# Cross-attention, product with the values: one matmul of 64 columns for the key block that two heads share

## The chip, the cores and the metric

The program runs on one core of a Trainium2 chip. Its time is device microseconds for one launch; lower is better. A profiled execution comes with it, in which every instruction of every engine has a start and a duration. Engines are called as in the profile: PE (TensorE's matmuls), PEld (its weight loads), DVE (VectorE), ACT (ScalarE), POOL (GpSimd), SP (SyncE), and SPq for the queue in which SyncE issues its transfers.

## The reference, cut to what matters

```python
B, S, C, HEADS, HD = 8, 512, 640, 20, 32          # x: 8 batches of 512 tokens
q = heads(x @ to_q_w)                             # 20 heads of 32
k, v = heads(ctx @ to_k_w), heads(ctx @ to_v_w)   # ctx: 77 keys of 1024
p = softmax(q @ k.T / sqrt(HD))                   # 512 x 77 for each head
out = merge(p @ v) @ to_out_w + to_out_b + x
```

The reference names further key sets behind the 77 text keys; the context given has 77 keys, so they are empty.

## The kernel before, in words

All matmuls but the product with the values are done in split precision: each operand is kept as a high and a low part, and three matmuls (`PASSES`) make one product. The work behind the setup is cut into 40 units: a unit `u` is one batch `b = u // 5` and one group `g = u % 5` of 4 heads. TensorE's program is written out by hand. For each unit it issues `attend(u)`, the product of unit `u` with the values (L690), then half of the scores of unit `u + 2` (L671), the query projection of unit `u + 3` (L641, 15 matmuls), the other half of the scores, and an output projection of an earlier unit (L641 again, 15 matmuls). Each engine has such a list of its own, and semaphores join them.

The product with the values is in plain float32. VectorE transposes the probabilities in blocks of 32x32, so that the 32 partitions of a quarter `q` hold 32 keys of 128 tokens. Two heads, `e = 0` and `e = 1`, lie side by side in 154 columns: keys 0 to 31, 32 to 63 and 64 to 76 of the first, and in the same block of 32 as those last 13 keys, the first 19 of the second; then its keys 19 to 50 and 51 to 76. So each pair of heads has five blocks of 32, and the third belongs to both. For each head the program takes three blocks, and in the shared block the rows of the other head are zeros in the values' buffer `vq_s`. A matmul there has 32 rows, 32 columns of weights (values) and 128 moving columns, and it takes a tile of 32x32 of the array, at row `32 * q` and column `32 * h`. `attend` runs over the block `i` in the outermost loop, then over the quarter `q`, then over the head `h`: three rounds of 16 matmuls, each round over all 16 tiles. The first opens the sum in `psum`, the third closes it.

The values' buffer is filled by SyncE from a scratch in memory, `v_scratch`, in which a key's row holds the ten first heads of the pairs and then the ten second ones. `load_values(b, q)` (L252) issues six loads for one quarter of one batch, of 32, 32 and 13 rows for the first heads and 19, 32 and 26 rows for the second ones, each row 320 numbers in a piece. SyncE issues all transfers of the program, in an order written by hand: batch 0's values while the setup runs, batch 1's in units 2 and 3 (twelve loads in each), just ahead of the five loads of the output weights (L315) in unit 4, and from batch 2 on one quarter a unit. The key loads (L233) of a unit come behind them. ScalarE takes the output weights in `wo_hi` (L444), with the next queries queued behind it (L428); VectorE and TensorE wait for those.

Of the kernel before, what the change touches and what calls it, by code (L numbers as in the profile page):

```python
# [4 lines left out]
F32 = mybir.dt.float32  # L5
# [5 lines left out]
P = 128  # L11
B, S, C = 8, 512, 640
CA, KEYS = 1024, 77
HEADS, HD = 20, 32
# [12 lines left out]
Q4 = P // 32  # L27
# [4 lines left out]
SBANK, QBANK, OBANK, VBANK = 0, 2, 3, 4  # L32
# [4 lines left out]
PCOLS = TT * TCOLS  # L37
PSTEP = BANK // 2

BLOCKS = (((0, 32, 0), (0, 32, 32), (0, 13, 64)), ((13, 19, 0), (0, 32, 19), (0, 26, 51)))  # L40

A, BB = 0, 1
PART = ((0, 384), (384, 256))
# [9 lines left out]
def cross_attention(nc, xT, ctxT, wq, wk, wv, wo, bias, outT, v_scratch):  # L53
# [5 lines left out]
    v_rows = v_scratch.rearrange("k (b e c) -> (k b) e c", b=B, e=2)  # L59
# [6 lines left out]
    with stack:  # L66
# [3 lines left out]
        def sem(name):  # L70
            return stack.enter_context(nc.semaphore(name))


        ctx_n, wk_n, w_n, x_n = 2 * KC * CTX, 2 * KC * C, 2 * G * C, 2 * G * S
        wva_n, wvb_n = (2 * KC * n for _, n in PART)
        vq_n, kd_n = 2 * 6 * (C // 2), 2 * G * GK
        wvb_at = ctx_n
# [4 lines left out]
        k_at = q_at + 4 * S  # L82
        arena = sbuf("arena", [P, k_at + vq_n + kd_n], F32R)

        def part(start, n, pattern, **sizes):
            return arena[:, start:start + n].rearrange(pattern, **sizes)
# [16 lines left out]
        wo_s = part(x_n, w_n, "p (s k n) -> p s k n", s=2, k=G)  # L103
        assert x_n <= wva_n and x_n + w_n <= wva_at and 2 * x_n <= wk_n

        vq_s = part(k_at, vq_n, "p (b e i n) -> p b e i n", b=2, e=2, i=3)
        kd_s = part(k_at + vq_n, kd_n, "p (g s n) -> p g s n", g=G, s=2)
        assert k_n <= vq_n and k_n <= (KC - 1) * C

# [3 lines left out]
        pT = work[:, 2 * PCOLS:3 * PCOLS].rearrange("p (t n) -> p t n", t=TT)  # L113
# [15 lines left out]
        psum = stack.enter_context(nc.psum_tensor("psum", [P, 8, BANK], F32))  # L129
# [9 lines left out]
        vq_in = [sem(f"vq_in{i}") for i in range(2)]  # L139
# [69 lines left out]
        def _(sp):  # L209
# [37 lines left out]

            def load_values(b, q):
                for e in range(2):
                    for i, (row, count, key) in enumerate(BLOCKS[e]):  # L250
                        at = b * KEYS + key
                        sp.dma_start(vq_s[32 * q + row:32 * q + row + count, b % 2, e, i, :].bitcast(F32),  # L252
                                     v_rows[at:at + count, e, :]).then_inc(vq_in[b % 2], 16)

            def load_residual(j):
                src = xT_t[j % G][:, (j // G) * S:(j // G + 1) * S]
                sp.dma_start(tile(j), src).then_inc(late_in[j - LATE] if j >= LATE else resid_in[j % RSLOTS], 16)
# [20 lines left out]
            for q in range(Q4):  # L278
                load_values(0, q)
# [10 lines left out]
            for u in range(UNITS - 1):  # L290
                b, g = u // G, u % G
# [5 lines left out]
                if b == 0 and g >= 2:  # L297
                    if g == 2:
                        wait_v_stored(2)
                        wait_v_stored(6)  # L300
                    for q in ((0, 1), (2, 3), ())[g - 2]:
                        load_values(1, q)
                elif 1 <= b < B - 1 and g < Q4:
                    if g == 0:
                        sp.wait_ge(pv_ready, u)
                        if b == 1:
                            for n in range(7, 10):
                                wait_v_stored(n)
                    load_values(b + 1, g)
# [22 lines left out]
            for m in range(G - 1):  # L332
                j = LATE + m
# [62 lines left out]
        def _(act):  # L396
            def split_hi(n):
                _, _, places = loads[n]
                act.wait_ge(stage_in[n % STAGES], 16 * (n // STAGES + 1))
                for at, dst in places:  # L400
                    cols = dst.shape[-1]
                    done = nc.scalar.activation(dst[:, HI, :], stage[:, n % STAGES, at:at + cols], ACT.Copy)  # L402
                done.then_inc(hi_done, 1)
# [87 lines left out]
        def _(dve):  # L491
# [3 lines left out]
            def split_lo(n):  # L495
                _, _, places = loads[n]
                dve.wait_ge(hi_done, n + 1)
                for at, dst in places:
                    cols = dst.shape[-1]
                    done = lo(dst[:, LO, :], stage[:, n % STAGES, at:at + cols], dst[:, HI, :])  # L500
                done.then_inc(lo_done, 1)
# [96 lines left out]
        def _(pe):  # L598
# [76 lines left out]
            def attend(u):  # L675
                b, g = u // G, u % G
                if g == 0:
                    pe.wait_ge(vq_in[b % 2], 16 * 24 * (b // 2 + 1))
                if u >= 1:
                    pe.wait_ge(al_done, u)  # L680
                else:
                    pe.wait_ge(v_moved, 5)
                pe.wait_ge(tr_done, 2 * (u + 1))
                for i in range(3):
                    for q in range(Q4):
                        rows = slice(32 * q, 32 * q + 32)
                        for h in range(GH):
                            e, pair = h % 2, h // 2
                            j, m = 5 * pair + 2 * e + i, 2 * g + pair
                            done = nc.tensor.matmul(psum[h * HD:(h + 1) * HD, VBANK + q, 0:P],  # L690
                                                    vq_s[rows, b % 2, e, i, m * HD:(m + 1) * HD].bitcast(F32),
                                                    pT[rows, :, 32 * j:32 * j + 32], start=i == 0, stop=i == 2)
                done.then_inc(pv_ready, 1)

            def output(j, bank):
# [45 lines left out]
            for u in range(UNITS - 1):  # L741
                attend(u)
                if unit(u + 2):
                    scores(u + 2, 0)
                if unit(u + 3):
                    queries(u + 3)
                if u - G >= 0 and not unit(u + 3) and unit(u + 2):
                    output(u - G, OBANK)
                if unit(u + 2):
                    scores(u + 2, 1)  # L750
                for n in V_IN.get(u, ()):
                    values(n)
                if u - G >= 0 and (unit(u + 3) or not unit(u + 2)):
                    output(u - G, OBANK)
            output(LATE - 1, QBANK)
            last_output(0, range(0, G - 1))
            last_output(1, range(0, G - 1))
            attend(UNITS - 1)
            last_output(2, range(0, G - 1))
            for n in range(3):  # L760
# [34 lines left out]
```

## Time and profile before

| | us |
|---|---|
| median of 3 runs | 499.52 (499.29 to 500.72) |
| the profiled execution | 497.77 |
| its span, first to last instruction | 496.0 |
| PE busy in the span | 482.7 (97%) |
| PEld busy | 410.7 (83%) |
| DVE busy | 373.3 (75%) |
| ACT busy | 159.8 (32%) |
| POOL busy | 163.5 (33%) |

The profiled execution's time is that of the launch, and its span stands inside it; the runs without a profile are what is compared at the end. An engine is busy while one of its instructions runs, and waiting or issuing a transfer is not counted. Matmuls overlap in the array, so a row's start says when one is begun, and the step from start to start what it costs when they follow each other.

### The profile page before, as it was taken

To read this page: it belongs to the slowest core of one execution; us is meant where nothing else is said; L and a number is where in the kernel's file an instruction comes from. 1 tells how busy PE (TensorE), PEld (TensorE's weight loads), DVE (VectorE), ACT (ScalarE), POOL (GpSimd) and SP (SyncE) were. 2 spreads that over 40 slices of the span, in tenths; PEclk is the share of its full clock that TensorE was granted. 3 is DMA by queue.
4 is the path that set the end of the run, shared out by engine and by line. 5 is a ranking of instruction groups with operands and counts; after the bars stand their busy time and mean duration, and the time that the engine had idled before them with its cause. 6 is when DMAs were issued, how large, how long until landed. Compare 5 with 4: busy or idle time off the path is not lost.

```text
span 496.0 us, 13788 instructions
## 1 busy us (share of the span) xinstructions
PE 482.7 (97%) x6033; PEld 410.7 (83%) x6033; DVE 373.3 (75%) x575; ACT 159.8 (32%) x263; POOL 163.5 (33%) x147
## 2 busy tenths in 40 slices
PE   7999999999599999999999999999999999999797
PEld 7999998888488888878888788888888888888686
DVE  5864355888687888878888888888888888878713
ACT  6854123343433233233233233333232232222100
POOL 2081013543643343334433343333433331212100
PEclk9999999999799999999999999999999999999999
DMA  8999212234523344332343244323342333111332
GB/s 292 352 305 361 70 47 80 67 84 120 190 86 92 91 111 125 93 92 92 106 127 92 75 123 124 96 77 104 112 124 77 92 102 90 45 44 56 95 130 106
DMA packets 46341, 58.84 MB, mean 119 GB/s; under 512 B 16458, under 2 KB 26666, under 8 KB 46250
## 3 DMA queue, kind: packets, MB, share of 16 engines
q1 hardware_dynamic: 46282, 57.97, 37.8%
q8 instruction: 47, 0.77, 0.7%
q14 instruction: 12, 0.10, 0.1%
HBM read 42.72 MB, written 16.86 MB: 120 GB/s over the span
## 4 chain that ended last, share of the span: by engine, by line
PE 87%; SPq 4%; DVE 4%; DMA 3%; ACT 1%; issue 1%; POOL 0%; DVEq 0%; ACTq 0%
PE psum L641 52%; PE psum L671 13%; PE psum L690 10%; PE psum L611 6%; PE psum L629 5%; SPq L252 2%; DMA work<-wk 1%; DMA arena<-wo_scratch 1%; SPq L233 1%; DVE work L518 1%; DVE arena L493 1%; DVE smax L516 1%; DVE ssum L524 1%; SPq L227 1%; ACT work L424 1%
## 5 line engine op out<-in xcount | busy, mean ns | idle before, releaser
L641 PE MATMUL psum<-arena 128*128 128x512 f32 (+1 forms) x1215 | 287.5, 389 | 2.8 <-DVE io L555 2.8
L641 PEld LDWEIGHTS psum<-arena 128*128 128x128 f32 x1215 | 223.5, 189 | 45.9 <-DVE io L555 3.0
L368 POOL TENSOR_TENSOR work<-work,ssum 128x616 f32<-128x616 f32 x80 | 97.6, 1220 | 241.8 <-DVE ssum L526 241.8
L424 ACT ACTIVATE work<-work 128x616 f32<-128x616 f32 x80 | 57.7, 721 | 173.5 <-DVE work L518 173.5
L524 DVE TENSOR_REDUCE ssum<-work 128x8 f32<-128x616 f32 x80 | 63.6, 795 | 36.3 <-ACT work L424 35.0
L671 PE MATMUL psum<-arena 128*128 128x308 f32 x480 | 85.7, 314 | 5.3 <-DVE work L518 5.2
L671 PEld LDWEIGHTS psum<-arena 128*128 128x128 f32 x480 | 72.9, 190 | 16.3 <-issue 12.9
L535 DVE STREAM_TRANSPOSE work<-work 128x640 f32<-128x640 f32 x80 | 67.0, 838 | 17.9 <-PE psum L690 17.9
L493 DVE TENSOR_TENSOR arena<-psum,arena 128x512 fp32r<-128x512 f32 (+1 forms) x90 | 57.8, 649 | 28.8 <-ACT arena L428 19.9
L516 DVE TENSOR_REDUCE smax<-psum 128x8 f32<-128x616 f32 x80 | 62.9, 787 | 8.4 <-PE psum L671 8.4
L518 DVE TENSOR_TENSOR work<-psum,smax 128x616 f32<-128x616 f32 x80 | 64.0, 800 | 2.7
L690 PE MATMUL psum<-work,arena 32*32 32x128 f32 x3840 | 59.4, 278 | 0.0
L690 PEld LDWEIGHTS psum<-work,arena 32*32 32x32 f32 x3840 | 44.7, 103 | 16.8 <-issue 12.4
L374 POOL TENSOR_TENSOR arena<-xstage,arena 128x512 fp32r<-128x512 f32 x35 | 45.1, 1291 | 28.6 <-ACT arena L440 28.6
L432 ACT ACTIVATE arena<-psum 128x512 fp32r<-128x512 f32 x40 | 23.9, 599 | 85.4 <-PE psum L690 85.4
L629 PE MATMUL psum<-arena 128*128 128x384 f32 (+3 forms) x240 | 36.6, 309 | 0.0
L493 DVE TENSOR_TENSOR arena<-work,arena 128x640 fp32r<-128x640 f32 (+4 forms) x42 | 27.4, 701 | 11.9 <-ACT arena L402 11.5
L611 PE MATMUL psum<-arena 128*128 128x308 f32 x240 | 34.7, 305 | 1.5 <-DVE arena L493 1.4
L611 PEld LDWEIGHTS psum<-arena 128*128 128x128 f32 x240 | 34.0, 188 | 2.2 <-DVE arena L493 1.7
L629 PEld LDWEIGHTS psum<-arena 128*128 128x128 f32 (+1 forms) x240 | 35.4, 184 | 0.3
L428 ACT ACTIVATE arena<-psum 128x512 fp32r<-128x512 f32 x40 | 23.9, 598 | 27.7 <-PE psum L641 27.7
L555 DVE SCALAR_TENSOR_TENSOR io<-psum,bias_sb,io 128x512 f32<-128x512 f32 x35 | 25.0, 714 | 4.4 <-PE psum L641 4.4
(22 smaller groups left out, 110.1 us busy)
## 6 DMA issues: line engine op xcount, KB each, us to landing
xstage<-xT SPq DMA_DIRECT2D x37, 256.0 KB, 4.0
io<-xT SPq DMA_DIRECT2D x35, 256.0 KB, 4.0
outT<-io SPq DMA_DIRECT2D x35, 256.0 KB, 2.9
arena<-v_scratch SPq DMA_DIRECT2D x96, 40.0 KB
k_scratch<-arena SPq DMA_DIRECT2D x4, 770.0 KB, 6.8
arena<-k_scratch SPq DMA_DIRECT2D x140, 19.2 KB, 2.1
work<-wk SPq DMA_DIRECT2D x8, 320.0 KB, 4.8
work<-wv SPq DMA_DIRECT2D x8, 320.0 KB, 5.2
```

The lines of the kernel that those rows point to most:

```text
L368: nc.gpsimd.tensor_tensor(p, p, rows8(ssum, i).unsqueeze(3).broadcast_to([P, TT, 2, KEYS]), ALU.mult).then_inc(norm_done, 1)
L424: nc.scalar.activation(p, p, ACT.Exp, scale=SCALE).then_inc(exp_done, 1)
L493: return nc.vector.tensor_tensor(dst_lo, whole, dst_hi.bitcast(F32), ALU.subtract)
L516: nc.vector.reduce_max(top, s, AXIS_X).then_inc(max_done, 1)
L518: nc.vector.tensor_tensor(p, s, top.unsqueeze(3).broadcast_to([P, TT, 2, KEYS]), ALU.subtract).then_inc(sub_done, 1)
L524: nc.vector.reduce_sum(rows, heads(half_prob(u, i)), AXIS_X).then_inc(sum_done, 1)
L535: nc.vector.transpose(pT[:, i * 2:(i + 1) * 2, :].rearrange("p t n -> p (t n)"), half_prob(u, i)).then_inc(tr_done, 1)
L611: last = nc.tensor.matmul(psum[:, k_banks[group][m], 0:HALF], wk_s[:, a, k, m * P:(m + 1) * P], ctx_s[:, c, k, group * HALF:(group + 1) * ...
L629: last = nc.tensor.matmul(psum[0:count, bank, 0:PART[h][1]], ctx_s[:, a, k, at:at + count], wv_s[h][:, c, k, :], start=k == 0 and i == 0, ...
L641: last = nc.tensor.matmul(psum[:, bank, cols], w[:, a, k, m * P:(m + 1) * P], moving[:, c, k, cols], start=(k == 0 and i == 0), stop=(k == ...
L671: last = nc.tensor.matmul(out, q_s[:, u % 2, a, t * P:(t + 1) * P], kd_s[:, g, c, :], start=n == 0, stop=n == 2)
L690: done = nc.tensor.matmul(psum[h * HD:(h + 1) * HD, VBANK + q, 0:P], vq_s[rows, b % 2, e, i, m * HD:(m + 1) * HD].bitcast(F32), pT[rows, : ...
```

## The change

For the shared block the values of both heads lie side by side, as 64 columns: `v_shared` has for each pair of heads 32 numbers of the first and 32 of the second, with rows 0 to 12 filled for the one and rows 13 to 31 for the other, and zeros elsewhere. One matmul of 32 rows and 64 columns for each quarter and each pair, 8 in all, opens the sum for both heads. The other two blocks of each head stay as they were, 32 matmuls in two rounds. The values' loads stay six for a quarter; in the two for the shared block a row of 320 numbers goes to ten places of 32.

```diff
-BLOCKS = (((0, 32, 0), (0, 32, 32), (0, 13, 64)), ((13, 19, 0), (0, 32, 19), (0, 26, 51)))
+ALONE = (((32, 0), (32, 32)), ((32, 19), (26, 51)))
+SHARED = ((0, 13, 64), (13, 19, 0))
+V_LOADS = 6
...
-        vq_s = part(k_at, vq_n, "p (b e i n) -> p b e i n", b=2, e=2, i=3)
+        v_alone = part(k_at, 8 * (C // 2), "p (b e i n) -> p b e i n", b=2, e=2, i=2)
+        v_shared = part(k_at + 8 * (C // 2), 2 * C, "p (b m e d) -> p b m e d", b=2, e=2, d=HD)
...
             def load_values(b, q):
                 for e in range(2):
-                    for i, (row, count, key) in enumerate(BLOCKS[e]):
+                    for i, (count, key) in enumerate(ALONE[e]):
                         at = b * KEYS + key
-                        sp.dma_start(vq_s[32 * q + row:32 * q + row + count, b % 2, e, i, :].bitcast(F32),
+                        sp.dma_start(v_alone[32 * q:32 * q + count, b % 2, e, i, :].bitcast(F32),
                                      v_rows[at:at + count, e, :]).then_inc(vq_in[b % 2], 16)
+                    row, count, key = SHARED[e]
+                    at = b * KEYS + key
+                    sp.dma_start(v_shared[32 * q + row:32 * q + row + count, b % 2, :, e, :].bitcast(F32),
+                                 v_rows[at:at + count, e, :].rearrange("k (m d) -> k m d", d=HD)
+                                 ).then_inc(vq_in[b % 2], 16)
...
-                for i in range(3):
+                for q in range(Q4):
+                    rows = slice(32 * q, 32 * q + 32)
+                    for pair in range(2):
+                        at = 32 * (5 * pair + 2)
+                        nc.tensor.matmul(psum[pair * 2 * HD:(pair + 1) * 2 * HD, VBANK + q, 0:P],
+                                         v_shared[rows, b % 2, 2 * g + pair, :, :].rearrange("p e d -> p (e d)"
+                                                                                             ).bitcast(F32),
+                                         pT[rows, :, at:at + 32], start=True, stop=False)
+
+                for i in range(2):
                     for q in range(Q4):
                         rows = slice(32 * q, 32 * q + 32)
                         for h in range(GH):
                             e, pair = h % 2, h // 2
-                            j, m = 5 * pair + 2 * e + i, 2 * g + pair
+                            j, m = 5 * pair + 3 * e + i, 2 * g + pair
                             done = nc.tensor.matmul(psum[h * HD:(h + 1) * HD, VBANK + q, 0:P],
-                                                    vq_s[rows, b % 2, e, i, m * HD:(m + 1) * HD].bitcast(F32),
-                                                    pT[rows, :, 32 * j:32 * j + 32], start=i == 0, stop=i == 2)
+                                                    v_alone[rows, b % 2, e, i, m * HD:(m + 1) * HD].bitcast(F32),
+                                                    pT[rows, :, 32 * j:32 * j + 32], start=False, stop=i == 1)
```

On TensorE, around the product with the values of a unit in the steady part (L641 is the projections, L671 the scores, L690 the product with the values), the program before reads so; a row is a line, an operation, the tile that it writes and reads, and the size of what it writes.

```order
L641 MATMUL psum<-arena 128x512 x15
L671 MATMUL psum<-arena 128x2x154 x6
L641 MATMUL psum<-arena 128x512 x15
L690 MATMUL psum<-work,arena 32x128 x48
L671 MATMUL psum<-arena 128x2x154 x6
L641 MATMUL psum<-arena 128x512 x15
```

In the changed program the same place reads so, where L650 is the projections, L680 the scores, L698 the shared block and L709 the other two.

```order
L650 MATMUL psum<-arena 128x512 x15
L680 MATMUL psum<-arena 128x2x154 x6
L650 MATMUL psum<-arena 128x512 x15
L698 MATMUL psum<-work,arena 64x128 x8
L709 MATMUL psum<-work,arena 32x128 x32
L680 MATMUL psum<-arena 128x2x154 x6
L650 MATMUL psum<-arena 128x512 x15
```

Of 48 matmuls that write 32 partitions, 8 that write 64 and 32 that write 32 are left, and nothing around them moved.

On SyncE, from a quarter of batch 1's values (L252, of unit 3) to the loads of the output weights (L315), with the keys (L233), the store of values (L241) and a tile of x (L227) between them, the program before reads so.

```order
L252 DMA arena<-v_scratch 32x320 x2
L252 DMA arena<-v_scratch 13x320
L252 DMA arena<-v_scratch 19x320
L252 DMA arena<-v_scratch 32x320
L252 DMA arena<-v_scratch 26x320
L233 DMA arena<-k_scratch 32x2x77 x4
L241 DMA v_scratch<-io 208x1x128
L227 DMA xstage<-xT 128x512
L315 DMA arena<-wo_scratch 128x640 x5
```

In the changed program (L256 the blocks of one head, L260 the shared one, L237 the keys, L245 the store, L231 x, L324 the output weights) it reads so.

```order
L256 DMA arena<-v_scratch 32x320 x2
L260 DMA arena<-v_scratch 13x10x32
L256 DMA arena<-v_scratch 32x320
L256 DMA arena<-v_scratch 26x320
L260 DMA arena<-v_scratch 19x10x32
L237 DMA arena<-k_scratch 32x2x77 x4
L245 DMA v_scratch<-io 208x1x128
L231 DMA xstage<-xT 128x512
L324 DMA arena<-wo_scratch 128x640 x5
```

The number of loads and their place stay; the two of the shared block write ten pieces of 32 numbers in each row, and the one of 19 rows is now the last of the six.

## Rows read from the trace of the kernel before

**Rows 1.** The page: busy time of PE and others; the chain that ended last.

```profile
PE 482.7 (97%) x6033; PEld 410.7 (83%) x6033; DVE 373.3 (75%) x575; ACT 159.8 (32%) x263; POOL 163.5 (33%) x147
...
PE 87%; SPq 4%; DVE 4%; DMA 3%; ACT 1%; issue 1%; POOL 0%; DVEq 0%; ACTq 0%
PE psum L641 52%; PE psum L671 13%; PE psum L690 10%; PE psum L611 6%; PE psum L629 5%; SPq L252 2%; DMA work<-wk 1%; DMA arena<-wo_scratch 1%; SPq L233 1%; DVE work L518 1%; DVE arena L493 1%; DVE smax L516 1%; DVE ssum L524 1%; SPq L227 1%; ACT work L424 1%
```

**Rows 2.** Timeline of PE, 249 to 266 us: start, length, engine, line, operands.

```profile
249.62 3.58 PE L641 MATMUL psum<-arena 128*128 128x512 f32 x15
253.13 1.49 PE L690 MATMUL psum<-work,arena 32*32 32x128 f32 x96
254.55 1.12 PE L671 MATMUL psum<-arena 128*128 128x308 f32 x6
255.51 3.59 PE L641 MATMUL psum<-arena 128*128 128x512 f32 x15
258.94 1.02 PE L671 MATMUL psum<-arena 128*128 128x308 f32 x6
```

**Rows 3.** Windows, L690 on PE: window, length, busy (records begun), clock, DMA, GB/s.

```profile
253.13:253.24 0.11, 0.11 (x16) 1.00 0.37 67
253.13:253.45 0.32, 0.32 (x32) 1.00 0.23 45
253.13:253.57 0.44, 0.44 (x34) 1.00 0.17 33
253.13:253.88 0.75, 0.75 (x61) 1.00 0.10 19
253.13:254.00 0.87, 0.87 (x68) 1.00 0.09 17
```

**Rows 4.** Timeline of SyncE's queue, 99 to 125 us.

```profile
100.88 5.96 SPq L252 DMA_DIRECT2D arena<-v_scratch  x12
106.88 2.47 SPq L233 DMA_DIRECT2D arena<-k_scratch  x4
...
111.61 4.78 SPq L252 DMA_DIRECT2D arena<-v_scratch  x12
...
120.84 2.26 SPq L315 DMA_DIRECT2D arena<-wo_scratch  x5
```

**Rows 5.** Chain that ended last, 100 to 127 us: loads of 32, 13, 19 rows.

```profile
102.54 0.42 SPq L252
...
103.00 0.40 SPq L252
...
103.45 0.24 SPq L252
...
121.25 5.30 DMA arena<-wo_scratch
```

**Rows 6.** Timelines of ACT and PE at the stall; idle time ahead in brackets.

```profile
125.75 1.56 ACT L444 ACTIVATE arena<-arena 128x640 fp32r<-128x640 f32 x2 [2.62 <-DMA arena<-wo_scratch]
...
130.94 1.88 PE L671 MATMUL psum<-arena 128*128 128x308 f32 x6 [5.01 <-DVE work L518]
```

**Rows 7.** The page, weight loads: busy us, mean ns of one, idle before.

```profile
L641 PEld LDWEIGHTS psum<-arena 128*128 128x128 f32 x1215 | 223.5, 189 | 45.9 <-DVE io L555 3.0
...
L690 PEld LDWEIGHTS psum<-work,arena 32*32 32x32 f32 x3840 | 44.7, 103 | 16.8 <-issue 12.4
```

**Rows 8.** Line L233, the key loads: duration on SyncE's queue, ns, min/median/max.

```profile
L233 SPq DMA_DIRECT2D arena<-k_scratch x140: 544/594/1497, 62.6 to 414.3; - x140
```

**Rows 9.** Waits of SyncE's queue, whole span, then 131 to 480: us, times, longest.

```profile
SPq L261 <- DVE io L555: 99.7, 35, 9.4
...
SPq L241 <- ACT io L417: 16.0, 7, 7.9
...
SPq L233 <- PE psum L671: 49.6, 28, 6.8
```

More of the change, by code:

```diff
@@ L677, in attend @@
                 if g == 0:
-                    pe.wait_ge(vq_in[b % 2], 16 * 24 * (b // 2 + 1))
+                    pe.wait_ge(vq_in[b % 2], 16 * V_LOADS * Q4 * (b // 2 + 1))
                 if u >= 1:
```

## The prediction, made before the change was run

> **What bounds the kernel now.** The first view is the page: its shares show TensorE busy for 97% of the span, and the chain that ended last lies on it for 87%, with 10% of the chain in the values' product at L690, while SyncE's queue holds 4% [rows 1]. So a nanosecond saved or added in the values' product counts nearly once for each unit, and SyncE has one place in which it, and not TensorE, sets the pace. The second view is TensorE's timeline in the steady part [rows 2]: a unit is L641, L690, L671, L641, L671 without a gap, about 10 us, and L690 takes 254.55 - 253.13 = 1.42 us of it. The third view cuts one such product into windows [rows 3]. Each float32 matmul stands there as two records, so 48 matmuls are 96. The first 16 records start within 0.11 us, one every 0.007 us; by 253.45 there are 32. Then comes a pause: 2 records in the next 0.12 us, and a second such pause between 253.88 and 254.00 with 7. The pauses mark where a round of 16 ends and the next begins. The first round thus takes 253.45 - 253.13 = 0.32 us, the second 253.88 - 253.45 = 0.43.
>
> The last view is the chain between 100 and 127 us, where it runs through SyncE. Twenty-four value loads are issued there in 5.96 and 4.78 us, back to back with the key loads, and the five loads of the output weights stand behind them at 120.84 [rows 4]. They land 5.30 us later [rows 5], ScalarE waits 2.62 us for them, and TensorE stands still for 5.01 us until 130.94 [rows 6]. What SyncE loses in those 24 loads, TensorE loses there, one to one.
>
> **The change, part by part.** Removed from each unit: one round of 16 matmuls of 32 columns, 32 records. Added: 8 matmuls of 64 columns, 16 records. Unchanged: two rounds of 16. I count 34 units, those behind the stall; the six products before it end under a stall whose end SyncE sets.
>
> First round. Eight matmuls fewer, at the pace at which the first round starts its passes: 8 x 0.007 = -0.06 us [rows 3]. Their weights are wider. A load of 32 columns takes 0.103 us and one of 128 takes 0.189 [rows 7], so on a line between the two 64 columns take 0.132: +0.03 us, once, since the second pass waits for its own load. The bounds: nothing, if the loads hide each other; and the whole round saved to the pace of the later ones, 0.43 / 16 = 0.027 each, -0.21 us, if the product is bound by how many matmuls are handed over.
>
> A new seam. The rounds are now of two shapes, 32x64 and 32x32. No row shows this seam. The nearest is the one into the product from the whole array: 15 matmuls of L641 take 258.94 - 255.51 = 3.43 us to the next start when L671 follows, and 253.13 - 249.62 = 3.51 when L690 follows [rows 2]. That is +0.08 us for a change of shape, and I take it. The bounds: nothing, if the two shapes count as one, and 0.08. The Trainium skill, page "TensorEngine Tiling (Array Packing)", section "Key Properties", speaks against the change: it says that switching the tiling mode, not only the tile, drains TensorE. The trace agrees at the seam it has. By that rule the sum keeps this 0.08; without it the sum would be 34 x 0.08 = 2.7 us lower.
>
> The second round. In the trace the round right behind a change of shape is the fast one, 0.32 us against 0.43 [rows 3]. Behind the new seam stands the second round. By the row it is nearest to it should start as the first does now, with everything ahead of it finished and its matmuls queued: -0.11 us. The bounds are -0.11 and nothing, if the first round is fast because the product's beginning had 3.5 us of L641 in which to be queued.
>
> The third round and the way out to L671 are the same instructions as before: nothing. Sum for a unit: -0.06 + 0.03 + 0.08 - 0.11 = -0.06 us, for 34 units -2.0 us.
>
> The loads of the shared block. Their number stays, two in each quarter of a batch. Each row of 320 numbers now goes to ten places of 32 numbers, so a load of 13 rows is 130 pieces and one of 19 rows 190. In the chain the two took 0.40 and 0.24 us to issue [rows 5]. The nearest row is a load of two dimensions, the keys' with 32 rows of 2 pieces: 0.594 us [rows 8]. I take that for both: 2 x 0.594 - 0.64 = +0.55 us in each quarter. In the stretch that TensorE waits for lie four quarters: +2.2 us. The bounds: nothing, if a second dimension costs only the keys; and a price by pieces, 0.594 / 64 = 0.0093 us each, so 1.21 + 1.76 - 0.64 = +2.3 us a quarter, +9.3 us in the stretch.
>
> Elsewhere these loads are covered. The first batch's four quarters, issued by 62 us, stand ahead of a wait of SyncE's queue for ScalarE's moves of the values of up to 7.9 us [rows 9]; without that cover it would be another +2.2. From the third batch on, SyncE waits 99.7 us over 35 units at its stores, 2.8 us each, and 49.6 us over 28 at the keys [rows 9], so 0.55 us more a unit, and even 2.3, goes into waits. If that cover were gone, the next late things would be the store of a tile and the residual behind it, loaded two units ahead of use.
>
> No wait is added: the same 24 loads are counted, and TensorE waits for them at the head of a batch as before. The buffers take the same room; the other engines have the same instructions.
>
> Sum: -2.0 + 2.2 = +0.2 us. The profiled execution took 497.77 us, its span 496.0; with the sum it would take 498.0. The median of the runs is 1.75 us above the profiled one, so I forecast **499.7 us**. About 0.3% (1.5 us) is what a measurement of this kernel can tell from no change, so the forecast is no change: two effects of some 2 us against each other.
>
> **The rivals.**
> 1. The matmuls' number sets the product's time. For it: the later rounds' pace of 0.027 us a matmul is four times that of the first, so something hands them over slowly. Against it: the first round's pace, and the pauses, which come once a round and not once a matmul. Without a seam it gives 8 x 0.027 x 34 = -7.3, with the loads' 2.2 it is -5.1: 494.4 us. With the seam paid it is (-0.21 + 0.08) x 34 + 2.2 = -2.2: 497.3. Faster.
> 2. The seam is paid and the second round stays slow. For it: the second and third round are both slow now, though all their operands are ready. Against it: the only round behind a seam is fast. It gives (-0.06 + 0.03 + 0.08) x 34 = +1.7, with the loads +3.9: 503.4 us. Slower.
> 3. Short pieces cost SyncE by their number. The place is the stretch from 100 to 121 us, the price 9.3 us there; it decides from 1.0 us a quarter on, as 4 x 1.0 - 2.0 is above 1.5. For it: the keys' loads, with 64 pieces, issue in 0.594 us and a one-dimensional load of 32 rows in 0.42 [rows 5, 8]. Against it: with two dimensions or ten, it is still one instruction. It gives -2.0 + 9.3 = +7.3: 506.8 us, and a TensorE stall near 12 us in place of 5.01. Slower.
>
> **How the numbers follow.** Forecast 0.37, with its own range 498.0 to 502.0: 0.25 of it within 0.3%, 0.08 slower, since its loads can cost more than two dimensions do, and 0.04 faster. Rival 1 has 0.25, 0.24 of it faster and 0.01 within; rival 2 0.20 and rival 3 0.18, all slower. So faster 0.28, within 0.3% 0.26, slower 0.46. The range runs from 495.0, leaving out rival 1's lower end, to 506.0, leaving out the upper part of rival 3: about 2 in 10 outside.
>
> **What would show it.** In the profile after, the product should take about 1.36 us from its first matmul to L671's in a steady unit, with the first 16 matmuls of 32x32 started within some 0.15 us. A product of 1.2 us means rival 1; 1.47 or more, rival 2. The two loads of a quarter should take about 0.6 us each on SyncE, and TensorE's stall near 130 us about 7.2 us; at 1.2 us and more a load it is rival 3. The forecast is wrong if the product gets longer than 1.42 us, or if the stall grows by more than 4 us.

## The result, and the profile after

The changed kernel takes 503.57 us (median of 8 runs, 501.22 to 504.45), the one before 499.55 (8 runs on the same chip, 498.20 to 500.72): a ratio of 1.0073 with an interval of 1.0051 to 1.0095. It is slower by 0.7%. The forecast was 499.7 and no change; 503.57 lies in the range, on the side that was given 0.46. The profiled execution took 504.03 us, its span 502.2, which is 6.2 more than before.

The page of the changed kernel, as in [rows 1]: TensorE's busy time went up, though 640 fewer of its records are issued.

```profile
PE 486.1 (97%) x5393; PEld 408.1 (81%) x5393; DVE 373.5 (74%) x575; ACT 159.7 (32%) x263; POOL 163.4 (33%) x147
...
PE psum L650 54%; PE psum L680 15%; PE psum L709 7%; PE psum L638 6%; PE psum L620 6%; PE psum L698 3%; DMA work<-wk 1%; DMA arena<-wo_scratch 1%; DVE arena L502 1%; DVE work L527 1%; DVE smax L525 1%; DMA xstage<-xT 1%; DVE ssum L533 0%; ACT work L433 0%; SPq L237 0%
```

**The product.** TensorE's timeline in the steady part, as in [rows 2]; L698 is the shared block, L709 the two rounds of 16, L680 the scores.

```profile
253.17 3.58 PE L650 MATMUL psum<-arena 128*128 128x512 f32 x15
256.68 0.47 PE L698 MATMUL psum<-work,arena 32*64 32x128 f32 x16
257.08 1.07 PE L709 MATMUL psum<-work,arena 32*32 32x128 f32 x64
258.08 1.13 PE L680 MATMUL psum<-arena 128*128 128x308 f32 x6
```

The product takes 258.08 - 256.68 = 1.40 us, against 1.42 before. Over the steady units the means are 1.403 and 1.415, so 0.012 us are gained in a unit. Windows over the same product, first of L698 alone, then of L709 alone (the columns of [rows 3]):

```profile
256.68:256.78 0.10, 0.10 (x8) 1.00 0.32 72
256.68:256.90 0.22, 0.22 (x16) 1.00 0.35 69
```

```profile
256.68:257.09 0.41, 0.01 (x1) 1.00 0.22 42
256.68:257.40 0.72, 0.32 (x32) 1.00 0.12 24
256.68:257.41 0.73, 0.33 (x33) 1.00 0.12 24
256.68:257.52 0.84, 0.44 (x34) 1.00 0.10 21
```

The first round of the kernel before, by windows of the same kind:

```profile
253.13:253.37 0.24, 0.24 (x32) 1.00 0.30 58
253.13:253.46 0.33, 0.33 (x33) 1.00 0.23 44
```

The 16 records of the shared round are all begun by 256.90, and none follows until 257.08. By the starts of the single records this pause at the seam is 0.197 us long, where the first round before ended in one of 0.085. The shared round with its seam takes 257.08 - 256.68 = 0.40 us, where the first round before took 0.32. The second round, 32 records, is now as quick as the first was: its successor, record 33, starts 0.32 us behind its first and record 34 0.43, as in the first round before; the second round there took 0.43. What follows takes 258.08 - 257.40 = 0.68 us, before 0.66. These lengths are the same in all steady units to within 0.002 us.

**SyncE.** Its queue from 102 us to the loads of the output weights, as in [rows 4] (L256 values of one head, L260 of the shared block, L237 keys, L324 output weights).

```profile
102.16 0.79 SPq L256 DMA_DIRECT2D arena<-v_scratch  x2
102.99 0.26 SPq L260 DMA_DIRECT2D arena<-v_scratch  x1
103.29 2.98 SPq L256 DMA_DIRECT2D arena<-v_scratch  x2
106.31 0.40 SPq L260 DMA_DIRECT2D arena<-v_scratch  x1
...
107.59 0.26 SPq L260 DMA_DIRECT2D arena<-v_scratch  x1
107.89 3.36 SPq L237 DMA_DIRECT2D arena<-k_scratch  x4
...
114.82 0.26 SPq L260 DMA_DIRECT2D arena<-v_scratch  x1
115.12 1.98 SPq L256 DMA_DIRECT2D arena<-v_scratch  x2
...
118.41 0.26 SPq L260 DMA_DIRECT2D arena<-v_scratch  x1
118.71 3.54 SPq L237 DMA_DIRECT2D arena<-k_scratch  x4
...
123.89 3.32 SPq L324 DMA_DIRECT2D arena<-wo_scratch  x5
```

The loads of the shared block are not what got longer: 0.40 us for 13 rows and 0.26 for 19, against 0.40 and 0.24 [rows 5]. What got longer stands right behind the load of 19 rows, four times: two loads of values take 2.98 and 1.98 us where two take 0.79 elsewhere, four loads of keys 3.36 and 3.54 where they took 2.47 [rows 4]. In sum SyncE stands about 1 us longer at five transfers of this stretch (the pair of 2.98 holds two of them), before at two. The output weights are issued at 123.89 in place of 120.84 [rows 4], 3.05 us later.

**The stall and what is behind it.** The chain from the output weights, then TensorE's timeline at the stall and at a later pause.

```profile
124.30 5.11 DMA arena<-wo_scratch
```

```profile
133.80 1.88 PE L680 MATMUL psum<-arena 128*128 128x308 f32 x6 [7.96 <-DVE work L527]
135.48 5.17 PE L650 MATMUL psum<-arena 128*128 128x512 f32 x15
...
470.94 15.23 PE L650 MATMUL psum<-arena 128*128 128x512 f32 x54 [2.76 <-DVE io L564]
```

In the kernel before the first of these three rows is in [rows 6], with a wait of 5.01; the other two read there:

```profile
132.62 4.55 PE L641 MATMUL psum<-arena 128*128 128x512 f32 x15
...
467.35 12.56 PE L641 MATMUL psum<-arena 128*128 128x512 f32 x54 [2.75 <-DVE io L555]
```

The transfer takes about as long as before (5.11 and 5.30 [rows 5]), and the stall grew by 7.96 - 5.01 = 2.95 us. The same 15 matmuls behind it take 0.62 us more, and the same 54 behind the pause at the end 2.67 more. The granted clock tells why: the third column from the end of the windows is its mean, 1.00 for 2.4 GHz and 0.50 for 1.2. Changed kernel first, then before:

```profile
134.00:144.90 10.90, 10.90 (x47) 0.78 0.09 17
471.00:486.10 15.10, 15.10 (x55) 0.81 0.48 156
```

```profile
131.00:141.40 10.40, 10.40 (x44) 0.82 0.07 18
467.00:480.00 13.00, 12.65 (x75) 1.00 0.55 182
```

Behind the first stall part of the stretch runs at 1.2 GHz in both kernels: worked out from these means, 2 x 0.22 x 10.9 = 4.8 us of it in the changed one and 2 x 0.18 x 10.4 = 3.7 in the one before, and 1.1 us more at half the clock is 0.55 us lost. Behind the pause of 2.75 us near 467 it fell in the profiled execution of the changed kernel and not in that of the one before. For these two executions the sum is 2.95 + 0.62 + 2.67 - 0.4 for the product, 5.8 of the 6.2 us; 0.4 are not traced. How much of it is the change's is the question of the experiments.

### The profile page after: what moved, and what is told of

The parts are those of the page before. It is cut to its first block, busy times and chain, and to the rows that moved or that the text cites. A ratio compares the mean times of both kernels' runs of the same rounds, so it can differ in the third digit from the quotient of the medians.

```text
span 502.2 us, 12508 instructions
## 1 busy us (share of the span) xinstructions
PE 486.1 (97%) x5393; PEld 408.1 (81%) x5393; DVE 373.5 (74%) x575; ACT 159.7 (32%) x263; POOL 163.4 (33%) x147
## 4 chain that ended last, share of the span: by engine, by line
PE 91%; DVE 3%; DMA 3%; ACT 1%; SPq 1%; issue 0%; POOL 0%; DVEq 0%; ACTq 0%
PE psum L650 54%; PE psum L680 15%; PE psum L709 7%; PE psum L638 6%; PE psum L620 6%; PE psum L698 3%; DMA work<-wk 1%; DMA arena<-wo_scratch 1%; DVE arena L502 1%; DVE work L527 1%; DVE smax L525 1%; DMA xstage<-xT 1%; DVE ssum L533 0%; ACT work L433 0%; SPq L237 0%
## 5 line engine op out<-in xcount | busy, mean ns | idle before, releaser
L650 PE MATMUL psum<-arena 128*128 128x512 f32 (+1 forms) x1215 | 291.1, 392 | 2.8 <-DVE io L564 2.8
L650 PEld LDWEIGHTS psum<-arena 128*128 128x128 f32 x1215 | 225.8, 191 | 47.1 <-DVE io L564 3.0
L680 PE MATMUL psum<-arena 128*128 128x308 f32 x480 | 85.9, 315 | 8.3 <-DVE work L527 8.2
L680 PEld LDWEIGHTS psum<-arena 128*128 128x128 f32 x480 | 73.1, 190 | 19.3 <-issue 15.8
L709 PE MATMUL psum<-work,arena 32*32 32x128 f32 x2560 | 42.7, 278 | 0.0
L709 PEld LDWEIGHTS psum<-work,arena 32*32 32x32 f32 x2560 | 30.3, 103 | 8.6 <-issue 6.9
```

The costliest lines, as they stand in the source:

```text
L650: last = nc.tensor.matmul(psum[:, bank, cols], w[:, a, k, m * P:(m + 1) * P], moving[:, c, k, cols], start=(k == 0 and i == 0), stop=(k == ...
L680: last = nc.tensor.matmul(out, q_s[:, u % 2, a, t * P:(t + 1) * P], kd_s[:, g, c, :], start=n == 0, stop=n == 2)
```

## The experiments

Two theories were set against each other first. L: the loss is SyncE's, by the shared block's loads in the stretch that ends in the stall. K: what differs beyond that is TensorE's clock, above all the half clock at the end, which comes and goes from run to run in both kernels.

### E1: the loads alone

The buffers and loads of the changed kernel with the three rounds of 16 matmuls of 32 columns:

```diff
...
-                for i in range(2):
+                for i in range(3):
...
+                            if i == 2 - 2 * e:
+                                w = v_shared[rows, b % 2, m, e, :]
+                            else:
+                                w = v_alone[rows, b % 2, e, i - e, m * HD:(m + 1) * HD]
```

> The changed loads with the product of before: 48 matmuls of 32x32, which read the shared block's 32 columns from the new place. Theory L (the lost time is SyncE's: behind each load of 190 pieces the next transfer waits some 1.1 us, so the output weights are issued about 3 us later): the weights are issued near 124 us, TensorE stands still for about 8.0 us there as in the changed kernel, the product takes 1.415 us, and the time is 503 to 504.5 us. Rival P (the lost time comes from the product's new shape): a stall of 5.0 us and 499.5 us.

505.48 us (503.02 to 507.06, 6 runs), ratio 1.0112 [1.0071, 1.0152]. The output weights are issued at 124.91, and:

```profile
135.71 1.88 PE L680 MATMUL psum<-arena 128*128 128x308 f32 x6 [9.58 <-DVE work L527]
```

The product takes 1.417 us, as before. So the loads alone make the loss. The stall is larger than expected, and the time 6.0 us above the kernel before, more than the 4.0 of the changed kernel: SyncE's queue has one wait more in this profile, at its first two loads of values (2.09 us), with no load of 19 rows just ahead of it.

### E2: the product alone

The matmuls of the changed kernel, with the shared block's rows loaded in one piece of 320 numbers as before, so that the values of the shared block stand at wrong places:

```diff
...
-                    sp.dma_start(v_shared[32 * q + row:32 * q + row + count, b % 2, :, e, :].bitcast(F32),
-                                 v_rows[at:at + count, e, :].rearrange("k (m d) -> k m d", d=HD)
-                                 ).then_inc(vq_in[b % 2], 16)
+                    sp.dma_start(v_shared[32 * q + row:32 * q + row + count, b % 2, e, :].bitcast(F32),
+                                 v_rows[at:at + count, e, :]).then_inc(vq_in[b % 2], 16)
...
```

> The changed product with loads as before, rows of 320 numbers in one piece; the shared block's weights then stand at wrong places, so the output differs. Theory L: a stall of 5.0 us, the product at 1.40 us from its first matmul to L680's, and with 34 units of -0.012 us a time of 499.1 us. Rival P: 503 us with a stall of 5.0.

499.78 us (497.21 to 501.46, 12 runs), ratio 1.0005 [0.9981, 1.0030]: no change. The output weights are issued at 120.84, as in the kernel before, the product takes 1.403 us, and the stall is no longer than there:

```profile
129.91 1.88 PE L679 MATMUL psum<-arena 128*128 128x308 f32 x6 [4.13 <-DVE work L526]
```

It is 0.88 us shorter than in the kernel before, with the output weights issued at the same time; by so much can two profiles differ here without a cause in the loads.

### E3: 19 rows as 16 and 3

```diff
-SHARED = ((0, 13, 64), (13, 19, 0))
-V_LOADS = 6
+SHARED = (((0, 13, 64),), ((13, 16, 0), (29, 3, 16)))
+V_LOADS = 7
...
```

> The changed kernel, with the load of 19 rows issued as one of 16 and one of 3 rows. Theory E (SyncE waits because the 190 pieces of 19 rows stand in one DMA engine's line, as 19 has no divisor up to 16 but 1; 16 rows are spread over 16 engines): the waits of 1.1 us behind these loads go, four more loads cost 4 x 0.3 = 1.2 us, the stall is 5.0 to 6.2 us and the time 499 to 501 us. Rival N (it is the number of pieces, 320 a quarter, whichever engine takes them): the waits stay, the stall is 8 to 9 us and the time 503.5 to 505 us.

501.13 us (498.07 to 502.58, 12 runs), ratio 1.0030 [1.0004, 1.0056]. SyncE's queue, pairs for the 19 rows and what follows them, and the waits that are left:

```profile
104.95 1.79 SPq L256 DMA_DIRECT2D arena<-v_scratch  x2
...
113.58 0.70 SPq L260 DMA_DIRECT2D arena<-v_scratch  x2
114.32 1.51 SPq L256 DMA_DIRECT2D arena<-v_scratch  x2
...
117.15 0.70 SPq L260 DMA_DIRECT2D arena<-v_scratch  x2
117.89 2.47 SPq L237 DMA_DIRECT2D arena<-k_scratch  x4
...
121.99 2.27 SPq L324 DMA_DIRECT2D arena<-wo_scratch  x5
```

Two waits are left, as many as in the kernel before: at 104.95, and at 114.32, the one that still stands right behind a pair. The other three pairs are followed by none. The four pairs themselves take 0.70 us each where the single loads took 0.26, which is 1.8 us more in all. The output weights come 1.15 us later than before, and the stall is 6.80. The keys at 117.89 start 0.8 us earlier than those at 118.71 in the changed kernel and don't wait, so what held those back was not TensorE's scores, for which they wait by semaphore.

### E11 and E12: 17 and 2, 18 and 1

E3 leaves two ways open: that 190 pieces in one load are too many where 160 are not, or that 19 rows are a bad number. The same edit with other cuts tells them apart, as the larger number of pieces stands with the better number of rows.

```diff
-SHARED = (((0, 13, 64),), ((13, 16, 0), (29, 3, 16)))
+SHARED = (((0, 13, 64),), ((13, 17, 0), (30, 2, 17)))
```

> The changed kernel with the load of 19 rows cut into 17 and 2: the larger one has 170 pieces. Leaves nothing out. What decides here is where SyncE stands for 1 us more in a transfer, in the stretch from 100 us to the loads of the output weights, which holds five such waits in the changed kernel, four of them right behind the load of 19 rows. Theory of the rows' number (a load whose rows divide badly goes by one line; the Trainium skill, page DMA: Bandwidth & Descriptors, the part on how many engines a DMA uses, says so of 17 as of 19): four waits or so stay behind the pair, and the output weights are issued at 124.5 us or later, with the four more loads. Theory of the pieces' number in one load (160 wait for nothing, 190 do): 170 stand near 160, so fewer waits, two or three in all, and less than in a cut of 18 and 1.

> The same with a cut into 18 and 1: the larger one has 180 pieces, more than the 170 of the other cut. Leaves nothing out. Theory of the rows' number: 18 rows divide into 9 lines, so the waits go as they did in the cut of 16 and 3, two in all, and the output weights are issued near 122.0 us. Theory of the pieces' number in one load: 180 pieces wait more than 170, so at least as many waits as in the cut of 17 and 2, and the output weights issued no earlier than there.

One run each, 506.76 us for 17 and 2, 500.58 for 18 and 1, beside 499.64 for the kernel before. The queue of E11, one of its pairs:

```profile
103.16 1.59 SPq L260 DMA_DIRECT2D arena<-v_scratch  x2
...
126.52 2.26 SPq L324 DMA_DIRECT2D arena<-wo_scratch  x5
```

And of E12, whose last row holds a wait inside the loads of the output weights:

```profile
103.20 1.13 SPq L260 DMA_DIRECT2D arena<-v_scratch  x2
...
123.59 3.68 SPq L324 DMA_DIRECT2D arena<-wo_scratch  x5
```

A pair takes 1.6 us with 170 pieces in 17 rows, 1.1 with 180 in 18, 0.70 with 160 in 16. In E11 it is the load of 2 rows that stands, 1.3 us each time, right behind the 17 rows. The number of pieces falls as a cause, on one profile of each with four pairs in it. The number of rows stands, but not in full: E12 was expected to have the output weights out near 122.0 and had them at 123.59, as each of its four pairs takes 0.4 us more than E3's. Whether that is a rest of the wait or the price of a row loaded by itself is open.

The DMA packets in the traces show what the number of rows does to the pieces, which are the only packets of 128 bytes in this stretch. In the changed kernel the 190 pieces of a load of 19 rows start one behind the other, most of them 9 ns apart, and take 1.8 to 2.0 us from the first to the last. The 190 of 17 and 2 rows in E11 go the same way, in 1.7 to 1.8 us. The 190 of 16 and 3 rows in E3 go several at a time and are through in 0.4 to 0.6 us, and so do the 180 of 18 rows in E12, in 0.3 to 0.5. So the pieces of 19 and of 17 rows form one line, those of 16 and of 18 do not. Why SyncE then stands at the transfer behind it is not shown. The Trainium skill, page "DMA: Bandwidth & Descriptors", section "Why a DMA increments its semaphore by 16 and not by 1", says that a transfer issued by SyncE is spread over as many engines, at most 16, as divide the slowest dimension on both sides. By that rule 19 and 17 rows go to one engine, 18 to nine, 16 to sixteen, in the order that the pairs show. The packets agree with one line for 19 and 17 rows and several for 18 and 16; no record here names the engine of a piece.

### E4 and E5: the output weights issued by ScalarE

Both kernels, changed (E4) and before (E5), with the five loads and the two semaphore waits ahead of them taken out of SyncE's list, and the loads put into ScalarE's list of unit 3:

```diff
...
+                if u == WO_UNIT - 1:
+                    act.wait_ge(wo_copied, 16)
+                    for k in range(G):
+                        nc.scalar.dma_start(wo_s[:, LO, k, :].bitcast(F32), wo_rows[k]).then_inc(wo_in[k], 16)
```

> The changed kernel, with the five loads of the output weights issued by ScalarE, behind its last move of the values, in place of SyncE. Theory L: they are issued near 119 us, whatever SyncE does; the stall near 130 us falls to 2 to 4 us, and the time to 496 to 499 us. Rival P: the stall falls by the same, but the product keeps its loss, so the time stays 4 us above that of before with the same edit.

> The kernel before, with the five loads of the output weights issued by ScalarE behind its last move of the values. If the loss of the changed kernel is SyncE's alone, the same edit takes its kernel and the one before near each other: the weights are issued near 118 us, the stall near 130 us falls from 5.0 to 2 to 3 us, the time is 495 to 498 us, and 0 to 2 us below the changed kernel with that edit, since its first batch-1 product need not wait for the values. If the product's shape cost something too, it would be 4 us below.

E4: 498.06 us (496.41 to 500.63, 12 runs), ratio 0.9974 [0.9950, 0.9997]. E5: 498.52 (496.77 to 500.85, 12 runs), 0.9984 [0.9961, 1.0008]. With SyncE's queue out of the way the two cannot be told apart. TensorE in E4, then TensorE and VectorE in E5:

```profile
126.48 0.48 PE L698 MATMUL psum<-work,arena 32*64 32x128 f32 x16 [1.91 <-DMA arena<-v_scratch]
...
130.38 1.88 PE L680 MATMUL psum<-arena 128*128 128x308 f32 x6 [2.43 <-DVE work L527]
```

```profile
130.04 1.88 PE L671 MATMUL psum<-arena 128*128 128x308 f32 x6 [4.38 <-DVE work L518]
```

```profile
126.19 2.15 DVE L493 TENSOR_TENSOR arena<-arena 128x640 fp32r<-128x640 f32 x1
```

The stall of E5 was expected at 2 to 3 us and stayed at 4.38, though the loads went out 3 us earlier, from 117.5 on: behind them stand the split of the output weights on ScalarE and this subtraction of 2.15 us on VectorE, ahead of the softmax for which TensorE waits. Later loads cost TensorE nearly their whole delay, earlier ones bring almost nothing. In E4 the late values themselves appear as a wait of 1.91 us, and the two waits together, 4.34, are E5's one.

### E6: the pause at the end filled

The kernel before with twelve matmuls into a free bank, which nobody reads, where TensorE pauses near 465 us:

```diff
+                if u == UNITS - 2:
+                    pe.wait_ge(ql_done, UNITS)
+                    for _ in range(12):
+                        nc.tensor.matmul(psum[:, QBANK, :], wq_s[:, HI, 0, 0:P], x_s[(B - 1) % 2][:, HI, 0, :],
+                                         start=True, stop=True)
```

> The kernel before, with 12 matmuls of 128x512 whose result nobody reads, put behind the last but one product with the values, where TensorE stands still for 2.75 us near 465 us. Theory K (in some executions the clock falls to half behind this pause, for 6.83 us in the profile of the changed kernel, and that is what makes the times of one kernel spread over 4 us): the pause is filled, the granted clock stays at 0.993 or above in all runs, none of them lies above 499 us, the median is near 497.4. Rival: the spread comes from elsewhere (transfers, the start): times spread as before, median 499.5 us or later by what the 12 matmuls overrun the pause.

497.29 us (496.19 to 499.15, 12 runs), ratio 0.9963 [0.9938, 0.9988]: below the medians of both kernels, with a granted clock of 0.993 or 0.997 in every run.

```profile
464.30 3.02 PE L746 MATMUL psum<-arena 128*128 128x512 f32 x12
467.15 12.50 PE L641 MATMUL psum<-arena 128*128 128x512 f32 x54
```

The 54 matmuls take 12.50 us. In the 29 runs of the kernel before beside E1 to E4, the 16 with a granted clock of 0.993 or more took 496.8 to 499.7 us, the 13 below 499.5 to 501.8. So K holds for the spread of a kernel's runs, some 2.5 us, and the kernel before has a low clock in many runs too, so it needs no change to come. Whether the change makes it come oftener was not tested, but the counts lean that way: of all 75 runs of the kernel before beside the experiments 31 have a granted clock of 0.993 or more, of the eight of the changed kernel none, and the longer stall alone does not keep a run below that, as the run of E12, with a stall of 7.76 us, has 0.993.

### E7 and E8: the seam and the shared round

E7 replaces the eight matmuls of 64 columns by eight of 32, for the first head of a pair alone; the second head's part of the shared block is left out. E8 leaves the shared block out altogether. One run each.

```diff
...
-                        nc.tensor.matmul(psum[pair * 2 * HD:(pair + 1) * 2 * HD, VBANK + q, 0:P],
-                                         v_shared[rows, b % 2, 2 * g + pair, :, :].rearrange("p e d -> p (e d)"
-                                                                                             ).bitcast(F32),
+                        nc.tensor.matmul(psum[pair * 2 * HD:pair * 2 * HD + HD, VBANK + q, 0:P],
+                                         v_shared[rows, b % 2, 2 * g + pair, 0, :].bitcast(F32),
...
-                                                    pT[rows, :, 32 * j:32 * j + 32], start=False, stop=i == 1)
+                                                    pT[rows, :, 32 * j:32 * j + 32], start=i == 0 and e == 1, stop=i == 1)
```

> The changed kernel, whose shared round has 8 matmuls of 32 columns in place of 64: the first heads' part alone, the second heads' part of the shared block is left out. All rounds are of one shape. If the step of 0.197 us from the last matmul of the shared round to the first of the next is the price of the change of shape, that step falls to about 0.08 us, and the product from 1.403 to 1.25 to 1.30 us. If it is the price of 64 columns or of 8 matmuls in a round, the step stays near 0.2 us and the product near 1.40.

> The changed kernel without the shared round: the shared block is left out of the sum, 32 matmuls in two rounds are left. The shared round costs what the product gets shorter by. If rounds go at 0.32 us for the first and 0.48 for one behind it, with 0.2 us to the scores, the product takes about 1.0 us, so the shared round with its seam costs 0.40 us, and the whole round of 16 in the kernel before, 1.415 - 1.0 = 0.41 us: the two are worth the same. If the shared round is half of a round, the product takes 1.2 us.

500.35 and 490.31 us. A steady product in E7, from its first row to the scores, then in E8:

```profile
255.58 0.34 PE L698 MATMUL psum<-work,arena 32*32 32x128 f32 x8
255.64 0.33 PE L708 MATMUL psum<-work,arena 32*32 32x128 f32 x4
255.71 0.31 PE L698 MATMUL psum<-work,arena 32*32 32x128 f32 x8
255.77 1.16 PE L708 MATMUL psum<-work,arena 32*32 32x128 f32 x60
256.86 1.13 PE L680 MATMUL psum<-arena 128*128 128x308 f32 x6
```

```profile
252.95 1.07 PE L700 MATMUL psum<-work,arena 32*32 32x128 f32 x64
253.95 1.11 PE L680 MATMUL psum<-arena 128*128 128x308 f32 x6
```

E7's product takes 1.283 us, E8's 0.999 (means over the steady units). E7 differs in more than the seam: the second heads open a sum of their own in the next round, and matmuls of that round (L708) start at 255.64, between the passes of the shared one (L698 again at 255.71). So 1.403 - 1.283 = 0.12 us is the price of the seam, of the wider weights and of the lost overlap together. The seam by itself is read from the pauses above, 0.197 - 0.085 = 0.11 us. The shared block costs 1.403 - 0.999 = 0.40 us as 8 matmuls of 64 columns and 1.415 - 0.999 = 0.42 as 16 of 32. The two rounds behind the seam run as they do by themselves: 0.404 + 0.999 = 1.403. E8's stall is 10.5 us: with six shorter products ahead of it TensorE stands there from 124.1 us on, 1.75 earlier than in the changed kernel, and the stall ends 0.8 later.

### E9 and E10: both covers

The kernel before (E9) and the changed one with the cut of 16 and 3 (E10), each with the edits of E4 and of E6.

> The kernel before with both covers: the output weights issued by ScalarE, and twelve matmuls that nobody reads in TensorE's pause near 465 us. Leaves nothing out. If the loads' place and the half clock at the end are two separate losses, their gains add: each alone took 1.2 and 2.2 us, so about 496 us, with a stall of TensorE near 130 us of 4.3 to 4.4 us and every granted clock at 0.993 or above. If the half clock behind the first stall brings more of it at the end, the gains overlap and it stays at 497.3.

> The changed kernel with the 19 rows in loads of 16 and 3, the output weights issued by ScalarE, and the same twelve matmuls in the pause near 465 us. Leaves nothing out. With SyncE's loss out of the way and the clock at 0.993 or above, only the product is left of the change: 34 times 0.012 us, so 0.4 us less than the kernel before with the same two edits, which is no difference that can be told (within 0.3%). If the changed product also costs something that the product's own length does not show, it is slower than that one by more than 0.3%.

E9: 497.88 us (497.15 to 498.36, 12 runs), ratio 0.9974 [0.9957, 0.9990]. E10: 497.39 (496.37 to 498.57, 12 runs), 0.9968 [0.9950, 0.9986]. All clocks are at 0.993 or more. The stall of E9 is 4.13 us.

E9 is no faster than E6, so the gains of E5 and E6 do not add; E5's interval reaches 1.0008, and its 1.2 us may be none. E10 is 0.49 us below E9, which is the size expected of the product, but less than can be told from nothing. E6, E9 and E10 lie below the medians of both kernels, by what is not part of the change.

## Why the prediction was wrong where it was, point by point

**The first round, the seam, the wider weights.** Forecast -0.06, +0.08 and +0.03, so 0.37 us for the first round with its seam; measured 0.40. Without the seam it went as forecast: the second pass starts 0.160 us behind the first in place of 0.133, and the last record of the round 0.207 in place of 0.233, so -0.03 for -0.06 and +0.03. A load of 64 columns takes 0.130 us in the profile after, 0.132 was put on the line between two rows. The seam is the term that was mis-sized: 0.197 - 0.085 = 0.11 us in place of 0.08. The Trainium skill, page "TensorEngine Tiling (Array Packing)", section "Key Properties", says that a change of the tiling mode drains TensorE. The pause of 0.197 us at this seam agrees with it.

**The second round.** Forecast -0.11, as fast as the first round had been, with its first 16 records begun within 0.15 us. Both held: 0.32 us in place of 0.43, and 0.14.

**The third round and the way out.** Forecast nothing; measured 0.68 us in place of 0.66, so +0.02. The sum for a unit is -0.03 + 0.11 - 0.11 + 0.02, by the means -0.012 us in place of -0.06: 34 x 0.012 = 0.4 us in place of 2.0. The product's term was mis-sized by 1.6 us, two thirds of it at the seam and the rest nearly all in the third round.

**The loads.** This step failed in its mechanism: "the nearest row is a load of two dimensions, the keys' with 32 rows of 2 pieces: 0.594 us", taken as the time in which SyncE issues the load. The loads take as long to issue as before, so the two-dimension price is nothing; in its place SyncE stands for about 1 us more behind the load of 19 rows, in a transfer that did not change. The sum in the stretch was 3.05 us, forecast 2.2; that the two are near each other is luck, as the cost that was forecast is not there. E1, E2 and E3 show the place, E11, E12 and the packets that it goes by the rows and not by the pieces. The bound by pieces, 9.3 us, and with it rival 3 had the right place and the wrong price: 180 pieces in 18 rows cost less than 170 in 17.

**"One to one."** TensorE loses what SyncE loses: held, on the side of later loads. E3, E12, the changed kernel, E1 and E11 issue the output weights at 121.99, 123.59, 123.89, 124.91 and 126.52, and stall for 6.80, 7.76, 7.96, 9.58 and 10.45 us, against 120.84 and 5.01 before: 5.68 us later, 5.44 longer. It is no closer than some 0.9 us: E3 stalls 1.79 us longer for 1.15 later, and E2 0.88 shorter at the same time of issue. To the other side E5 shows a floor near 4.3.

**"Elsewhere covered."** E4 agrees: with the output weights on another queue the loads, unchanged, cost nothing that can be measured.

**What had no term.** TensorE's clock. The 15 matmuls behind the stall take 0.62 us more than before, but the length of the stall does not set this: they take 5.29 us behind the 4.13 of E2 and 4.43 behind the 7.76 of E12. The effects with a shown cause in the change are 2.95 - 0.4 = 2.5 us of the 4.0 between the medians. The rest, 1.5 us, stays open; a half clock that falls oftener would make up for much of it, as a run with the lower clock is some 2.5 us longer, and was not tested.

**The rivals and the sum.** Rival 1 needed a product near 1.2 us, rival 2 one of 1.47; it is 1.40. Rival 2's 503.4 is close to the time measured, for another reason: its round got faster, and the loads cost more. The sign given for rival 3, 1.2 us and more a load, did not come, as the delay stands in another transfer than the one that was to be watched. The stall, 7.96 us, is above the 7.2 named for the forecast and below the 12 of rival 3. Both terms of the sum were put too low, by 1.6 us for the product and 0.85 for the loads, and the two errors add instead of cancelling. So the two effects that were to balance, -2.0 and +2.2, came as -0.4 and +3.05: the range held, and the forecast of no change did not.

## What to carry to other kernels

A transfer's price is not only its own issue: read how long the next one in the queue stands, and try a cut of its rows into numbers with large divisors before giving up a layout. A change of matmul shape inside a product has a price of its own, here 0.11 us, against 0.03 for half a round saved and 0.11 for a quicker round behind the seam; count seams before counting matmuls. A queue that a stall hangs on is asymmetric: a microsecond later is lost nearly in full, and what an earlier one brings ends at the next chain.

## What the runs showed of the hardware

- A load of 19 rows in 190 pieces of 128 bytes is issued in 0.26 us, and a transfer behind it stands for about 1 us more. Its pieces start 9 ns apart, in one line of 1.8 to 2.0 us. Cut into 16 and 3 rows the two loads take 0.70 us to issue, their pieces are through in 0.4 to 0.6 us, and one of four pairs is followed by a wait.
- A pause of TensorE of 2.75 us was followed by a stretch of mean granted clock 0.81 in the profiled execution of the changed kernel and 1.00 in that of the one before. With unread matmuls in its place the clock was 0.993 or more in all 36 runs of E6, E9 and E10.
- Between float32 matmuls on tiles of 32x64 and of 32x32 TensorE starts nothing for 0.197 us, and the round behind this pause is as quick as a product's first, 0.32 us in place of 0.43.
- Float32 matmuls on tiles of 32x32 and 32x64 do not gain by their number alone: 16 of 32 columns and 8 of 64 with a seam cost the same within 0.012 us.
